# Layer 1 of a two-layer transformer on one core: the gate's exponential on another engine, a table load in another place, two experts' matmuls in another place

## The chip, the cores and the metric

The kernel runs on one core of one Trainium2 chip. Its time is the device time of one execution in microseconds (us); the runs shown are several executions of the same program. The core has five engines with queues of their own, executed in order: TensorE (PE in the profile; PEld is its weight load), VectorE (DVE), ScalarE (ACT), GpSimd (POOL) and SyncE (SP), which here only issues transfers. Engines wait for each other through semaphores.

## The reference, cut to what matters

Input is x of 8 sequences x 128 tokens x 256 features. Layer 0 is causal attention, then a feed-forward block with attention and eight experts of its own; layer 1 is attention with a paged cache (8 heads of 32), then a mixture of experts in which every expert is computed densely. The change is in layer 1:

```python
logits = xf @ gate_w                                    # 8 experts
top_logits, top_idx = top_k(logits, 2)
gates = sum(one_hot(top_idx) * softmax(top_logits))     # two are not zero
h = gelu(einsum('nd,edh->neh', xf, w1) + b1)            # 8 experts, 128 wide
routed = einsum('ne,ned->nd', gates, einsum('neh,ehd->ned', h, w2) + b2)
shared = gelu(xf @ shared_w1 + shared_b1) @ shared_w2 + shared_b2
x = x + routed + shared
```

The softmax over two numbers is computed as one exponential of their difference e = exp(second - first), then 1/(1+e) and e/(1+e).

## The kernel before, in words

Everything is float32. `program` runs stages one after the other: layer 0 by pairs of sequences (A_run), routing and experts of layer 0 (B, C), the projections of layer 1 (D), and stage F, which is layer 1's attention and experts. Only F is touched by the change; GpSimd's part of F begins in `F_pool`.

**Steps.** F goes by pairs of sequences, four of them. Step `it` (from -1 to 3) does the experts of pair `it` and, interleaved with them, the attention of pair `it + 1`. So the first step has attention alone, the next three (steps 0, 1 and 2) have both, and the last (step 3) has experts alone. In the trace a step begins where the gate's logits are computed: steps 0, 1 and 2 begin at 638.70, 678.69 and 718.69 us, step 3 at 758.57 us.

**Attention of a pair.** It has four parts m (two sequences by two groups of heads), each in two halves u. `pe_scores` (L1649) computes the scores, `dve_l1_max` (L1829, L1834) masks them and finds the row maxima, `act_l1_exps` (L1984) takes the exponentials, `dve_l1_inv` (L1840) the inverse sums, GpSimd scales by them (`l1_scale`, L1598; VectorE for the first pair), `pe_probsT` (L1660) transposes, VectorE and ScalarE copy a half each from PSUM (`dve_probsT` L1856, `act_probsT` L1990), and `pe_values` (L1674) multiplies with the values. After two parts a sequence s is complete: VectorE copies it ("O", L1863), `pe_att_out` (L1683) applies the output matrix, ScalarE copies the result (`act_att_out`, L1994), `pe_att_T` (L1691) transposes it, VectorE copies it as ("XT", s) into xnT (L1863). xnT is the input of the gate and of the experts.

**Gate and experts of a pair.** `pe_gate_logits` (L1701) makes 8 logits for each token. `dve_gates` is a chain of 20 small VectorE operations: a copy of the logits (L1876), 12 that find the two largest and their difference (`top2`, L947 to L957), then ScalarE's exponential (L1999), three that make the two probabilities (L962 to L964), three that make the gates (L1881 to L1883). Meanwhile `pe_hidden` computes the hidden layers: four uses ("H", 0) to ("H", 3) of two experts each (L1711) and the shared layer "SH" (L1717); for each use ScalarE takes two Gelus (`act_experts`, L2004 and L2008). Then `pe_shared` transposes the gates and makes the shared output (L1726 to L1735), which VectorE takes at L1893, and `pe_expert` (L1743) computes the second matrix of each expert, which VectorE accumulates with its gate (`dve_expert`, L1906).

**PSUM banks.** Each use has a fixed bank, listed where Fa and Fm are made. The use "H" 0, 1, 2, 3, SH, gatesT, SY, expert 0 to expert 7 alternate between banks 6 and 7. So the matmuls of ("H", 2) wait until ScalarE has taken the Gelus of ("H", 0) out of bank 6, and ("H", 0) of the next step waits until VectorE has taken expert 7 out of bank 6. `claim` is TensorE's wait for a bank, `filled` a reader's wait for TensorE, `drained` a wait until the reader is done.

**Order.** It is written out by hand for each engine in `F_pe`, `F_dve`, `F_act` and `F_pool`. ScalarE has one table of functions loaded at a time; the compiler puts an ACT_TABLE_LOAD ahead of the first function that the loaded table lacks. A step on ScalarE is: the gate's Exp, ten Gelus, then Exps and copies of the attention.

## Time and profile before

| | |
|---|---|
| median of three runs | 790.78 us (787.40 to 794.75) |
| the profiled execution | 787.86 us, of it span 786.0 us |
| stage F's steps 0, 1, 2 | 39.99, 40.00, 39.88 us |
| step 3 with the final store | 27.43 us |
| TensorE busy | 648.3 us, 82% of the span |
| VectorE, ScalarE, GpSimd busy | 486.5, 308.4, 263.7 us |

The span is what the profiler saw from the first to the last instruction; the time has 1.86 us more around it. A row of the timeline gives the start, the duration, engine and line, output<-inputs, the shape, the count of records merged, and in brackets how long the engine stood idle before it and what released it. A float32 matmul leaves two records. Matmuls overlap each other in the pipeline, so the time of many is read from start to start. PEclk is the granted clock of TensorE: 1.00 is its full level (2.4 GHz), 0.50 the lower one (1.2 GHz).

### The profile page before, as it was taken

Reading aid. Unit: us, or ns where it says so; the run is one execution under the profiler, and the core shown is the slowest. Engines: PE = TensorE matmul, PEld = TensorE weight load, DVE = VectorE, ACT = ScalarE, POOL = GpSimd, SP = SyncE. Lnnn points to the kernel's source line nnn. Section 1 sums busy time; section 2 is a strip of 40 time slices with the busy share of each in tenths; the row PEclk is TensorE's granted clock in tenths of the full one; section 3 lists DMA queues with packets and bytes.
Section 4 is the critical chain, followed back from the end, with each engine's and each line's share of the span. In section 5 each row is a group of like instructions: output and inputs, shape, how many; then the busy total and the mean of one; then the engine's idle time right before and its main releaser. Section 6 shows DMA issues by size and latency. Waiting matters only on the chain.

```text
span 786.0 us, 11789 instructions
## 1 busy us (share of the span) xinstructions
PE 648.3 (82%) x3226; PEld 466.9 (59%) x3227; DVE 486.5 (62%) x1720; ACT 308.4 (39%) x996; POOL 263.7 (34%) x259
## 2 busy tenths in 40 slices
PE   5778798989998899889629999998444779798987
PEld 4446676666767677667415666565333457576765
DVE  3524886388855887556526777877285646565554
ACT  2515674376635764455211111111121535353531
POOL 0314653252223331611277778000707003131310
PEclk9579999999999999999859999999695699999999
DMA  8899000100000000204553221110321000000000
GB/s 298 289 386 336 1 2 0 14 2 1 2 28 0 0 0 0 90 2 146 174 157 101 56 60 50 44 49 28 93 68 52 10 1 1 14 2 14 0 15 14
DMA packets 45155, 51.14 MB, mean 65 GB/s; under 512 B 8326, under 2 KB 37770, under 8 KB 44849
## 3 DMA queue, kind: packets, MB, share of 16 engines
q1 hardware_dynamic: 39504, 43.09, 16.8%
q0 software_dynamic: 4896, 6.47, 3.1%
q10 hardware_dynamic: 704, 0.99, 0.4%
q8 instruction: 21, 0.34, 0.2%
q14 instruction: 30, 0.24, 0.1%
HBM read 34.91 MB, written 16.52 MB: 65 GB/s over the span
## 4 chain that ended last, share of the span: by engine, by line
PE 44%; issue 23%; DVE 14%; POOL 9%; ACT 8%; DMA 2%; POOLq 0%; DVEq 0%; SPq 0%; ACTq 0%
PE bank L1121 10%; PE bank L1156 5%; POOL swapped L863 3%; PE bank L412 3%; PE bank L1711 3%; PE bank L1743 2%; POOL kv_new L868 2%; PE bank L435 2%; ACT experts_w_w L1984 2%; PE bank L446 2%; PE bank L1674 1%; PE bank L308 1%; DVE experts_w_w L1906 1%; PE bank L336 1%; PE bank L1147 1%
## 5 line engine op out<-in xcount | busy, mean ns | idle before, releaser
L1121 PE MATMUL bank<-experts_w_w,xT 128*128 x184 | 88.7, 607 | 2.1 <-DVE xT L1163 2.1
L863 POOL TENSOR_TENSOR swapped<-swapped,const 128x512 f32<-128x512 f32 x40 | 51.0, 1279 | 96.9 <-ACT swapped L808 96.7
L412 PE MATMUL bank<-normedT,ffn_wq_wo 128*128 128x256 f32 x256 | 64.9, 402 | 0.0
L1598 POOL TENSOR_TENSOR experts_w_w<-experts_w_w,ffn_row_inv 128x512 f32<-128x512 f32 x24 | 24.7, 1039 | 116.0 <-DVE ffn_row_inv L1840 116.0
L773 ACT ACTIVATE probs<-probs,neg_max 128x128 f32<-128x128 f32 x128 | 49.8, 390 | 32.1 <-DVE neg_max L552 30.8
L868 POOL TENSOR_TENSOR kv_new<-kv_new,kv_old 128x512 f32<-128x512 f32 x32 | 33.3, 1039 | 85.3 <-DVE kv_old L713 85.3
L446 PE MATMUL bank<-ffn_wq_wo,ffn_oT 128*128 128x256 f32 x256 | 61.2, 382 | 0.7 <-ACT ffn_oT L849 0.7
L412 PEld LDWEIGHTS bank<-normedT,ffn_wq_wo 128*128 128x128 f32 x256 | 50.2, 201 | 13.1 <-issue 6.6
L773 ACT ACTIVATE kv_new<-kv_new,kv_old 128x128 f32<-128x128 f32 x128 | 49.8, 390 | 18.0 <-DVE kv_old L575 17.5
L446 PEld LDWEIGHTS bank<-ffn_wq_wo,ffn_oT 128*128 128x128 f32 x256 | 46.2, 190 | 7.7 <-ACT ffn_oT L849 2.2
L1121 PEld LDWEIGHTS bank<-experts_w_w,xT 128*128 128x128 f32 x184 | 33.8, 195 | 27.8 <-issue 26.7
L435 PE MATMUL bank<-probsT,ffn_v 128*128 128x512 f32 x64 | 33.8, 610 | 14.1 <-DVE probsT L579 14.1
L1156 PE MATMUL bank<-ffn_wq_wo,probsT 128*128 x184 | 43.7, 380 | 1.3 <-DVE probsT L1178 1.3
L807 ACT ACTIVATE swapped<-bank 64x512 f32<-64x512 f32 x40 | 23.7, 593 | 52.0 <-PE bank L412 39.1
L424 PEld LDWEIGHTS bank<-ffn_kT,ffn_qT 128*128 128x128 f32 x256 | 33.7, 194 | 13.9 <-DVE ffn_qT L631 7.1
L424 PE MATMUL bank<-ffn_kT,ffn_qT 128*128 128x128 f32 x256 | 34.6, 279 | 7.3 <-DVE ffn_qT L631 7.3
L1197 ACT ACTIVATE cond_v_masked<-bank 128x256 f32<-128x256 f32 x23 | 8.8, 383 | 79.9 <-PE bank L1156 79.9
L1093 POOL DMA_INDIRECT kv_old<-in_v_blocks,cache_rows x32 | 36.8, 1150 | 9.8 <-issue 9.8
L1984 ACT ACTIVATE experts_w_w<-experts_w_w,neg_max 128x256 f32<-128x256 f32 x64 | 31.7, 496 | 20.2 <-DVE neg_max L1834 20.2
L624 DVE TENSOR_TENSOR ffn_qT<-bank,const 128x512 f32<-128x512 f32 x32 | 21.9, 688 | 27.5 <-ACT swapped L808 27.5
L1315 POOL DMA_INDIRECT experts_w_w<-expert_rows,results_of_tokens x16 | 16.8, 1048 | 61.9 <-DMA expert_rows<-cond_v_masked 57.3
L639 DVE TENSOR_TENSOR probs<-probs,ffn_row_inv 128x512 f32<-128x512 f32 x32 | 36.8, 1152 | 1.1
(264 smaller groups left out, 1491.8 us busy)
## 6 DMA issues: line engine op xcount, KB each, us to landing
routed_rows<-kv_old SPq DMA_DIRECT2D x17, 512.0 KB, 7.5
experts_w_w<-in_w SPq DMA_DIRECT2D x16, 512.0 KB, 9.6
ffn_wq_wo<-in_w SPq DMA_DIRECT2D x8, 512.0 KB, 6.0
x_in<-routed_rows SPq DMA_DIRECT2D x23, 128.0 KB, 2.1
expert_rows<-cond_v_masked SPq DMA_DIRECT2D x23, 128.0 KB, 1.7
ffn_wq_wo<-in_wq SPq DMA_DIRECT2D x1, 2048.0 KB, 11.6
ffn_wq_wo<-in_wo SPq DMA_DIRECT2D x1, 2048.0 KB, 16.8
x_in<-in_x SPq DMA_DIRECT2D x4, 256.0 KB, 4.7
```

The costliest lines, as they stand in the source:

```text
L412: last = nc.tensor.matmul(b[:, i * 256:(i + 1) * 256], w, xnT[:, k, :], start=(k == 0), stop=(k == KC - 1))
L424: last = te.matmul(b[:, i * P:(i + 1) * P], fqT[:, g % 2, i, s * P:(s + 1) * P], fkT[:, g, s * P:(s + 1) * P], start=True, stop=True)
L435: te.matmul(b[:, :], fv[:, s, g * FHD:(g + 1) * FHD], probsT[:, n % 2, :], start=True, stop=True).then_inc(full_sem(Af, ("fO", n)), 1)
L446: last = te.matmul(bank[7][:, s * 256:(s + 1) * 256], foT[:, n % 2, i * P:(i + 1) * P], wo[:, 4 * g + i, :], start=(n == 0 and i == 0), st ...
L639: v.tensor_tensor(pr, pr, finv[:, n % 3, :].unsqueeze(2).broadcast_to([P, 4, P]), ALU.mult)\
L773: last = a.activation(x, x, ACT.Exp, bias=nmax[:, n % 3, i:i + 1], scale=scale, accum_out=sums(n, i))
L863: g.tensor_tensor(sw, sw, sin_b.unsqueeze(1).broadcast_to([P, 4, P]), ALU.mult).then_inc(sin_ready, 1)
L868: g.tensor_tensor(pr, pr, cinv[:, n % 3, :].unsqueeze(2).broadcast_to([P, 4, P]), ALU.mult)\
L1093: nc.gpsimd.indirect_dma_start(out=kv_old[:, b, at + i * HD1:at + (i + 1) * HD1], out_offset=None, in_=rows, in_offset=bass.IndirectOffset ...
L1121: last = te.matmul(b[:, :], rowsT[:, k % 2, q, :], w13[:, w, bass.ds(e, 1), q, :], start=(q == 0), stop=(q == KC - 1))
L1156: last = te.matmul(b[:, 0:256], hidT[:, k % 2, q, :], w2e[:, bass.ds(e, 1), q, :], start=(q == 0), stop=(q == F0 // P - 1))
L1984: last = a.activation(x, x, ACT.Exp, bias=neg_max[:, r, h:h + 1], scale=256.0 ** -0.5, accum_out=fsum[:, r, h:h + 1])
```

## The change

Four edits, all in stage F.

1. The gate's exponential is no longer an ACTIVATE of ScalarE but a power on GpSimd, e ** difference, with a tile `euler` filled once with 2.71828. It waits for the same VectorE step (12 of the gate) and raises the same semaphore. In GpSimd's queue it stands ahead of the scalings of the pair that follows, and one more stands at the end.
2. At the end of each step's attention ScalarE takes a Gelu of one column (b1_s) into a scratch tile.
3. `pe_gate_logits` waits for ("XT", 1) only ahead of the second sequence's matmuls, no longer ahead of the first's.
4. TensorE's experts 6 and 7 stand elsewhere; on VectorE expert 7 stands elsewhere.

```diff
+        def pool_gate_exp(it):
+            pool, g = nc.gpsimd, nc.gpsimd
+            pool.wait_ge(gate_step, it * GATE_STEPS + 12)
+            g.tensor_tensor(pexp[:, 1, 0:2], euler[:, :], pexp[:, 0, 0:2], ALU.pow).then_inc(gate_exp, 1)
...
         def F_pool():
...
-            for i in range(1, PAIRS):
+            g.memset(euler[:, :], 2.718281828459045).then_inc(euler_ready, 1)
+            pool.wait_ge(euler_ready, 1)
+            for i in range(1, PAIRS + 1):
+                pool_gate_exp(i - 1)
+                if i == PAIRS:
+                    break
...
         def pe_gate_logits(i):
-            for s in range(2):
-                drained(pe, Fa, i, ("XT", s))
+            drained(pe, Fa, i, ("XT", 0))
             b = claim(Fa, i, "logit")
             for s in range(2):
+                if s == 1:
+                    drained(pe, Fa, i, ("XT", 1))
...
         def act_experts(it):
-            act.wait_ge(gate_step, it * GATE_STEPS + 12)
-            a.activation(pexp[:, 1, 0:2], pexp[:, 0, 0:2], ACT.Exp).then_inc(gate_exp, 1)
...
                 act_att_out(i, 1)
+                nc.scalar.activation(gelu_scratch[:, :], b1_s[:, 0:1], ACT.Gelu)
```

What the moves do to the queues of step 1 is seen in the built programs. First TensorE, before, from the transposes of part 2 on (L1660 transposes of the probabilities, L1683 output matrix, L1674 values, L1743 an expert, L1691 transposes of the attention's output, L1649 scores of the next pair, L1701 logits, L1711 hidden layers; a row counts matmuls, not records):

```order
L1660 MATMUL bank<-const,experts_w_w 128x128 x8
L1683 MATMUL bank<-ffn_oT,attn_rowsT 128x256 x2
L1674 MATMUL bank<-probsT,kv_old 32x256 x2
L1674 MATMUL bank<-probsT,kv_new 32x256 x2
L1743 MATMUL bank<-ffn_wk_wv,experts_w_w 128x256 x2
L1660 MATMUL bank<-const,experts_w_w 128x128 x8
L1691 MATMUL bank<-const,cond_out 128x128 x2
L1743 MATMUL bank<-ffn_wk_wv,experts_w_w 128x256 x2
L1674 MATMUL bank<-probsT,kv_old 32x256 x2
L1674 MATMUL bank<-probsT,kv_new 32x256 x2
L1649 MATMUL bank<-ffn_wq_wo,ffn_qT 128x256 x4
L1683 MATMUL bank<-ffn_oT,attn_rowsT 128x256 x2
```

The same place on TensorE now (the lines have moved: L1674 transposes of the probabilities, L1697 output matrix, L1688 values, L1758 an expert, L1705 transposes of the output, L1663 scores):

```order
L1674 MATMUL bank<-const,experts_w_w 128x128 x8
L1697 MATMUL bank<-ffn_oT,attn_rowsT 128x256 x2
L1758 MATMUL bank<-ffn_wk_wv,experts_w_w 128x256 x2
L1688 MATMUL bank<-probsT,kv_old 32x256 x2
L1688 MATMUL bank<-probsT,kv_new 32x256 x2
L1674 MATMUL bank<-const,experts_w_w 128x128 x8
L1705 MATMUL bank<-const,cond_out 128x128 x2
L1688 MATMUL bank<-probsT,kv_old 32x256 x2
L1688 MATMUL bank<-probsT,kv_new 32x256 x2
L1663 MATMUL bank<-ffn_wq_wo,ffn_qT 128x256 x4
L1697 MATMUL bank<-ffn_oT,attn_rowsT 128x256 x2
L1758 MATMUL bank<-ffn_wk_wv,experts_w_w 128x256 x2
```

Expert 6 has moved from behind the values of part 2 to ahead of them, expert 7 from ahead of the values of part 3 to behind the second output matrix, that is, ahead of the last transposes.

On VectorE, the end of the same step now (L1879 the copies of XT(0), O(1) and XT(1); L1845 masks and maxima of the next pair's part 0; L1922 expert 7; L1892 the copy of the logits; rows of the accumulators are among them):

```order
L1879 COPY normedT<-bank 128x2x128
L1922 SCALAR_TENSOR_TENSOR experts_w_w<-bank,experts_w_w 128x256 x2
L185 MEMSET carrier 1x1
L1845 ISA experts_w_w,row_max<-bank,experts_w_w 128x256
L1845 ISA row_max 128x1
L1845 ISA experts_w_w,row_max<-bank,experts_w_w 128x256
L1845 ISA row_max 128x1
L1850 TENSOR_SCALAR neg_max<-row_max 128x2
L1892 COPY experts_w_w<-bank 128x16
```

Expert 7 stood before between the copies of XT(0) and O(1); now it stands behind the copy of XT(1), and the maxima of half 1 and the whole gate chain stand behind it.

On ScalarE, before, from the last copies of a step's attention to the Exps of the next (L1990 and L1994 copies, L1999 the gate's Exp, L2004 and L2008 Gelus, L1984 Exps):

```order
L1990 ACTIVATE probsT<-bank 128x512
L1994 ACTIVATE cond_out<-bank 128x256
L1999 ACTIVATE route_exp<-route_exp 128x2
L2004 ACT_TABLE_LOAD
L2004 ACTIVATE experts_w_w<-bank,ffn_oT 128x256 x8
L2008 ACTIVATE experts_w_w<-bank,ffn_oT 128x256 x2
L1984 ACT_TABLE_LOAD
L1984 ACTIVATE experts_w_w,ffn_row_sum<-experts_w_w,neg_max 128x256 x8
```

The same place on ScalarE now:

```order
L2006 ACTIVATE probsT<-bank 128x512
L2010 ACTIVATE cond_out<-bank 128x256
L2054 ACT_TABLE_LOAD
L2054 ACTIVATE gelu_scratch<-ffn_oT 128x1
L2018 ACTIVATE experts_w_w<-bank,ffn_oT 128x256 x8
L2022 ACTIVATE experts_w_w<-bank,ffn_oT 128x256 x2
L2000 ACT_TABLE_LOAD
L2000 ACTIVATE experts_w_w,ffn_row_sum<-experts_w_w,neg_max 128x256 x8
```

The number of table loads is the same. The Gelu table's load no longer stands behind the gate's exponential, and nothing stands between it and the copy of ("Y", 1).

## Rows read from the trace of the kernel before

**Rows 1.** The page's first line.

```profile
span 786.0 us, 11789 instructions
```

**Rows 2.** Windows, two whole steps, then two-us pieces: busy by engine, PEclk, DMA.

```profile
678.69:718.69 40.00, 35.13 (x203) 25.87 (x203) 23.33 (x102) 17.85 (x51) 8.23 (x8) 1.00 0.02 8
718.69:758.57 39.88, 35.78 (x194) 26.47 (x195) 22.27 (x94) 17.85 (x51) 8.23 (x8) 0.96 0.02 8
...
720.00:722.00 2.00, 2.00 (x6) 1.64 (x6) 1.64 (x10) 0.00 (x0) 0.00 (x0) 0.50 0.00 0
...
760.00:762.00 2.00, 2.00 (x7) 1.61 (x6) 1.66 (x11) 0.00 (x0) 0.00 (x0) 0.56 0.00 0
```

**Rows 3.** Timeline of TensorE: logits and hidden layers of steps 1, 2, 3.

```profile
678.69 1.03 PE L1701 MATMUL bank<-ffn_oT,normedT 128*128 128x8 f32 x8 [0.56 <-issue]
679.58 3.70 PE L1711 MATMUL bank<-normedT,cond_weights 128*128 128x256 f32 x16
684.86 3.72 PE L1711 MATMUL bank<-normedT,cond_weights 128*128 128x256 f32 x16 [1.57 <-ACT experts_w_w L2004]
688.41 1.89 PE L1717 MATMUL bank<-normedT,ffn_kT 128*128 128x256 f32 x8
...
719.87 5.08 PE L1711 MATMUL bank<-normedT,cond_weights 128*128 128x256 f32 x16
725.14 3.72 PE L1711 MATMUL bank<-normedT,cond_weights 128*128 128x256 f32 x16 [0.19 <-ACT experts_w_w L2004]
...
759.46 8.99 PE L1711 MATMUL bank<-normedT,cond_weights 128*128 128x256 f32 x32
768.29 1.89 PE L1717 MATMUL bank<-normedT,ffn_kT 128*128 128x256 f32 x8
```

**Rows 4.** Timeline of ScalarE: start of step 1's experts, end of its attention.

```profile
682.45 0.20 ACT L1999 ACTIVATE route_exp<-route_exp 128x2 f32<-128x2 f32 x1 [4.87 <-DVE route_exp L957]
682.67 1.28 ACT L2004 ACT_TABLE_LOAD   x1
683.96 1.57 ACT L2004 ACTIVATE experts_w_w<-bank,ffn_oT 128x256 f32<-128x256 f32 x4
...
712.99 0.60 ACT L1990 ACTIVATE probsT<-bank 128x512 f32<-128x512 f32 x1 [2.94 <-PE bank L1660]
717.19 0.38 ACT L1994 ACTIVATE cond_out<-bank 128x256 f32<-128x256 f32 x1 [3.60 <-PE bank L1683]
```

**Rows 5.** Timeline of TensorE: the tail of step 1.

```profile
709.96 0.62 PE L1674 MATMUL bank<-probsT,kv_old 128*32 128x256 f32 x4 [1.66 <-DVE probsT L1856]
...
711.92 1.04 PE L1660 MATMUL bank<-const,experts_w_w 128*128 128x128 f32 x8
...
713.97 0.63 PE L1674 MATMUL bank<-probsT,kv_old 128*32 128x256 f32 x4
...
717.72 0.41 PE L1691 MATMUL bank<-const,cond_out 128*128 128x128 f32 x2 [0.57 <-ACT cond_out L1994]
718.69 1.33 PE L1701 MATMUL bank<-ffn_oT,normedT 128*128 128x8 f32 x8 [0.56 <-issue]
```

**Rows 6.** Timeline of VectorE: step 1's gate chain (ends), expert 7, copy of XT(1).

```profile
679.76 0.17 DVE L1876 COPY experts_w_w<-bank 128x16 f32<-128x16 f32 x1 [0.27 <-PE bank L1701]
...
683.77 0.17 DVE L1883 TENSOR_TENSOR experts_w_w<-experts_w_w 128x16 f32<-128x16 f32 x1
...
714.08 0.87 DVE L1906 SCALAR_TENSOR_TENSOR experts_w_w<-bank,experts_w_w 128x256 f32<-128x256 f32 x2 [0.15 <-PE bank L1743]
...
718.16 0.42 DVE L1863 COPY normedT<-bank 128x256 f32<-128x256 f32 x1 [1.06 <-PE bank L1691]
```

**Rows 7.** GpSimd: one scaling of the timeline, and two groups by line.

```profile
710.06 1.04 POOL L1598 TENSOR_TENSOR experts_w_w<-experts_w_w,ffn_row_inv 128x512 f32<-128x512 f32 x1 [0.42 <-DVE ffn_row_inv L1840]
...
L876 POOL TENSOR_TENSOR rstd<-mean_squares,neg_half 128x1 f32<-128x1 f32 x8 | 5.4, 670 | 53.8 <-ACT mean_squares L800 53.8
L863 POOL TENSOR_TENSOR swapped<-swapped,const 128x512 f32<-128x512 f32 x40 | 51.0, 1279 | 96.9 <-ACT swapped L808 96.7
```

More of the change, by code:

```diff
@@ L1587, in program @@
         GATE_STEPS = 17
+        euler = sb("euler", [P, 2])
+        gelu_scratch = sb("gelu_scratch", [P, 1])
+        euler_ready = sem("euler_ready")
         def nth(i, m, u):
@@ L1786, in F_pe @@
                     pe_att_out(i, 0)
+                if moe:
+                    pe_expert(it, 6)
+                if att:
                     pe_values(i, 2)
@@ L1790, in F_pe @@
                     pe_kT(7)
-                if moe:
-                    pe_expert(it, 6)
                 if att:
@@ L1795, in F_pe @@
                     pe_att_T(i, 0)
-                if moe:
-                    pe_expert(it, 7)
-                if att:
                     pe_values(i, 3)
@@ L1802, in F_pe @@
                     pe_att_out(i, 1)
+                if moe:
+                    pe_expert(it, 7)
+                if att:
                     pe_att_T(i, 1)
@@ L1958, in F_dve @@
                     dve_att_rows(i, "XT", 0, xnT)
-                if moe:
-                    dve_expert(it, 7)
                 if att:
@@ L1965, in F_dve @@
                     dve_att_rows(i, "XT", 1, xnT)
-                    if i + 1 < PAIRS:
-                        dve_l1_max(i + 1, 0, 1)
+                if moe:
+                    dve_expert(it, 7)
+                if att and i + 1 < PAIRS:
+                    dve_l1_max(i + 1, 0, 1)
         def dve_kT(n):
```

## The prediction

> **What bounds the kernel now.** I read the page first. The span is 786.0 us [rows 1]. The change touches stage F alone, 147 us of the span, so I then asked for the windows of its steps. A full step takes 40.0 us and TensorE is busy for 35.1 of them, VectorE for 23.3, ScalarE for 17.9, GpSimd for 8.2 [rows 2]. TensorE sets the pace, and what can be won are its 5 us of gaps a step, and what it loses at the lower clock. The clock is 1.00 over the whole of step 1 and 0.96 over step 2. The two-us windows show where: 0.50 at 720 to 722 us, and 0.56 at 760 to 762, both in the hidden layers at the start of a step [rows 2]. The third view is TensorE's timeline, whose brackets name the gaps: 1.57 us in the middle of the hidden layers, for ScalarE's Gelu [rows 3], and in the tail 1.66 ahead of the values of part 2, 0.57 ahead of the last transposes and 0.56 ahead of the logits [rows 5]. Their sum is 4.4 of the 5 us.
>
> The gap of 1.57 has its cause in ScalarE's timeline. ScalarE waits 4.87 us for VectorE's difference, takes the gate's Exp at 682.45 (0.20 us), loads the Gelu table (1.28 us) and begins the Gelus at 683.96 [rows 4]. The first hidden use was full long before: 16 records of two uses take from 679.58 to about 683.1, so one use takes 1.8 us and ("H", 0) was ready at about 681.4.
>
> **Edits 1 and 2, the hidden layers.** In rows 3 the 16 records from 684.86 to 688.41 give 0.222 us from start to start. With no wait, the third use would begin at 679.58 + 16 x 0.222 = 683.13 and not at 684.86: 1.73 us less. Is ScalarE in time? It needs the table before ("H", 0) is full, and then 0.85 us for two Gelus (half of the 1.57 for four, and its overlap) against TensorE's 1.8 us a use, so it keeps up. The table load now follows the last copy of the attention (717.19 + 0.38 in the old times) and costs 1.28 plus some 0.2 for the one-column Gelu. In the new times worked out below the copy ends at 716.27, the load and the small Gelu at 717.75, and the first use is full at 718.5 + 1.8 = 720.3. So the load is hidden with 2.5 us to spare, at no cost.
>
> On the price of a load the Trainium skill (ScalarE: Activation LUTs, "What ACT_TABLE_LOAD costs") says 1.28 us for the load plus 1.38 us of drain, 2.66 in all. The trace differs: the first Gelu starts 0.01 us after the 1.28 end [rows 4]. By the page's price the cover would be 1.1 us and not 2.5, and the sum would be the same.
>
> The saving by step: step 0 and step 1 have the clock at 1.00, 1.73 us each (step 0 repeats the pattern of step 1 and is as long). In step 2 the logits take 1.18 us from start to start against 0.89, and the first 16 records 5.27 us (719.87 to 725.14, where 0.19 is waiting) against 3.55 [rows 3, 5]: 2.01 us in all are lost, 1.8 of them by the clock. In step 3, 32 records take 8.83 us (759.46 to 768.29) against 32 x 0.222 = 7.10: 1.73 us, all of it by the clock, since TensorE was slow enough never to wait. So at full clock the hidden layers give 1.73 + 1.73 + 2.01 + 1.73 = 7.2 us; if both low stretches stay where they are, they give 3.7.
>
> Does the low clock stay? Before it fell in step 2 (between the logits at 718.69 and the window at 720) TensorE had no gap longer than 1.66 us, and several short ones [rows 5]; the same tail ahead of step 1 was followed by no fall. Fewer gaps speak for a full clock, and I take that, with the other end (3.5 us less) kept for the range. The Trainium skill (TensorE: Matmul & The Clock Gate, "A second HAM failure mode: psum-queue depth-cycling") describes a kernel whose many short idles between groups of matmuls made the clock swing. The trace agrees in kind. By that rule the closed gaps bring the full clock back, and the sum is the 7.2; if it does not hold here, 3.7.
>
> **The exponential on GpSimd.** The trace has no power of two columns. The nearest rows are the power of one column, 0.67 us on average (L876), and a plain product of 512 columns, 1.28 us (L863) [rows 7]; below, ScalarE's 0.20. I take 0.8 us with hand-overs of 0.1 each, so the gate chain is 0.6 us longer than with ScalarE. The chain also begins behind expert 7 and one maximum on VectorE (below). It starts at about 719.45 and reaches the difference after 2.69 us as before (679.76 to 682.45 [rows 4, 6]), at 722.1. The power is seen at 723.1, and the six operations behind it take 1.3 us as before (682.65 to 683.94), to 724.4. It is needed by the transposes of the gates, behind 40 records (8.9 us) and the scores (1.1), at about 728.4. Slack is 4 us, so this edit costs nothing. GpSimd itself is idle there for 20 us; its next scalings come later.
>
> **Edit 4, the tail, replayed in the times of step 1.** Up to 708.3 nothing changes. Expert 6 (4 records, 4 x 0.222 = 0.9) now runs within the 1.66 us gap and the values of part 2 still begin at 709.96, since VectorE's copy sets them. The transposes of part 3 begin at 711.0 and not 711.92. They need GpSimd's scaling, which ends at 711.10 [rows 7], for their second half only, which comes at 711.46. They end at about 711.9. ScalarE's copy (0.60) then runs from 711.93 to 712.53 and not from 712.99, and the values of part 3 begin 0.14 after it, at 712.67 and not 713.97: 1.30 us earlier. Half a us of gap opens there, since expert 7 no longer fills it. Scores and output matrix follow without a gap as before, and the output is ready for ScalarE 3.2 us after the values begin (713.97 to 717.19): at 715.87. Its copy ends at 716.27. Expert 7 fills this wait and ends at 716.8, 0.4 later than the transposes could have begun. They begin at 716.80 and not 717.72, and end at about 717.2. VectorE copies XT(1) at 717.22.
>
> Edit 3: the first half of the logits (4 of 8 records, 0.5 us) runs beside this copy, and the second ends at about 718.2. But now a new wait is last. ("H", 0) uses bank 6, which expert 7 held. VectorE reaches it behind the copy of XT(1): 717.22 + 0.35 + 0.88 = 718.45 [durations in rows 6], so the hidden layers begin at 718.5. Before, at full clock, they would have begun at 718.69 + 0.89 = 719.58. The tail gives 1.08 us, three times: 3.2 us. Without the new wait it would be 1.35. Queued behind expert 7 on VectorE are the maxima of half 1 and the gate chain, whose slack was counted above. In the first step (attention alone) edit 3 gives its 0.5 us.
>
> The bounds of the tail: at best the 1.35 without the new wait. At worst the values of part 3 gain nothing, because a copy is late for another reason. Then expert 7 ends at 718.1 in place of a start of the transposes at 717.72, VectorE reaches it at 719.75, and the hidden layers begin at 719.8 against 719.58: 0.2 us lost a step.
>
> **The sum.** 7.2 + 3.2 + 0.5 = 10.9 us. In the profiled execution's own time: 787.86 - 10.9 = 777.0. The median of the runs stands 2.92 above it, so 790.78 - 10.9 = 779.9, and this is what I predict.
>
> **The rivals.**
> *The clock stays low at the start of a step, or falls at another.* For: it did in two of four steps with the same matmuls, and the logits and transposes around it stay thin work. Against: the gaps shrink. It costs 1.7 to 1.8 us for each stretch: with one 781.7, with two 783.4.
> *The tail does not move, its gap only changes place.* For: VectorE's copies set the values of parts 2 and 3, and expert 7 adds a wait for bank 6. Against: the transposes of part 3 wait for nothing later than 711.1. Then the hidden layers give 7.2 and edit 3 in the first step 0.5, and the tails lose 0.6: 790.78 - 7.1 = 783.7.
> *The hidden layers keep their wait,* because the Gelus are held by something else. Against: ScalarE's only entries ahead of them were the Exp and the load. Then 790.78 - 3.7 = 787.1.
> *Slower: the power on GpSimd becomes the bound.* Its place is the gate chain, its price all that goes beyond the 4 us of slack, in four steps. It costs from a power of 0.8 + 4 = 4.8 us on, and eats the 10.9 us at 4.8 + 10.9 / 4 = 7.5 us. At 9.5 us it would give 790.78 - 10.9 + 4 x 4.7 = 798.7. For it: nobody here has run a power with this operand, and the rows of L876 spread. Against: both rows are below 1.3 us.
>
> **How the numbers follow.** The forecast (full clock, tail moves) has 0.50; low clock in one or two stretches 0.27; the tail stays 0.12; the hidden wait stays 0.07; GpSimd 0.04. A measurement of this kernel tells about 1%, or 7.9 us, from no change; faster by more than that is below 782.9. It takes in the forecast and most of the one-stretch case, and half of those at 783: 0.70. Within 1%: 0.26. Slower 0.04. The range goes down to 774.5, where the tail gives its 1.35 and the runs fall as the profiled execution did (787.86 - 12 = 775.9, less some), and up to 786.5, which takes in both low stretches and the tail that stays.
>
> **What would show it.** Right: in the profile after, no idle ahead of the third hidden use; the Gelus begin at once behind the first; the load runs at the end of the step; values of part 3 begin 2.7 us after those of part 2 and not 4.0; steps of 37.2 us (40.0 - 1.73 - 1.08), and 25.7 for the last. GpSimd's power under 1.3 us. A small gap ahead of the first hidden use, ended by VectorE's expert 7. Wrong: granted clock of 0.5 at a step's start, a gap ahead of the gates' transposes ended by VectorE, or a load that delays the first Gelu.

## The result and the profile after

The changed kernel takes 780.03 us (median of four runs, 778.28 to 781.42), the kernel before in the same comparison 790.16 us (787.40 to 794.75). The ratio is 0.9871, with a 95% interval from 0.9827 to 0.9915: 10.1 us, 1.3%, less. The forecast was 779.9. Every ratio with an interval, here and below, leaves out runs over 1.5% above the fastest of their kernel; that is one run in all, gelu_only's longest (792.08 us), which is also its profiled one.

The page's first line:

```profile
span 776.4 us, 11795 instructions
```

The span is 9.6 us shorter. To see where, I cut stage F at two marks of each step: the first record of the hidden layers (L1711 before, L1726 now) and the first record of the shared layer (L1717, L1732). The windows of the four hidden stages (first mark to second) of the changed kernel, columns as in [rows 2]:

```profile
639.39:648.07 8.68, 8.68 (x35) 7.34 (x35) 3.51 (x22) 2.52 (x6) 0.73 (x1) 0.80 0.00 0
678.04:685.05 7.01, 7.01 (x32) 6.19 (x33) 3.98 (x24) 2.52 (x6) 0.69 (x1) 1.00 0.11 37
715.02:722.03 7.01, 7.01 (x32) 6.19 (x33) 3.98 (x24) 2.52 (x6) 0.69 (x1) 1.00 0.12 40
751.59:758.60 7.01, 7.01 (x32) 6.19 (x33) 3.13 (x19) 2.52 (x6) 0.69 (x1) 1.00 0.11 39
```

The same windows of the kernel before:

```profile
639.58:648.42 8.84, 7.26 (x34) 6.09 (x34) 3.27 (x19) 3.89 (x8) 0.00 (x0) 1.00 0.00 0
679.58:688.41 8.83, 7.25 (x34) 6.08 (x34) 3.26 (x19) 3.89 (x8) 0.00 (x0) 1.00 0.01 2
719.87:728.70 8.83, 8.64 (x33) 7.08 (x34) 3.25 (x19) 3.90 (x8) 0.00 (x0) 0.84 0.01 2
759.46:768.29 8.83, 8.83 (x35) 7.26 (x35) 3.26 (x19) 4.00 (x8) 0.00 (x0) 0.81 0.00 0
```

The hidden stage before is 8.83 us long four times, whether TensorE is at full clock and waits (7.25 us busy) or at the lower clock and does not (8.83 busy). Now it is 7.01 at full clock and never waits; in the one stage that ran at the lower clock it is 8.68. The rest of a step (shared layer to the next hidden layers, 685.05 to 715.02 in step 1 now) went from 31.16 to 29.97 in steps 0 and 1 (of the 31.46 that step 1 took before, 0.29 us is what the low clock cost the logits of step 2), and in step 2 from 30.76 to 29.56.

TensorE's timeline of the changed kernel, the tail of step 1 and the head of step 2; it answers to [rows 3, 5]:

```profile
704.79 1.03 PE L1758 MATMUL bank<-ffn_wk_wv,experts_w_w 128*128 128x256 f32 x4
706.60 0.63 PE L1688 MATMUL bank<-probsT,kv_old 128*32 128x256 f32 x4 [0.79 <-DVE probsT L1872]
707.06 0.60 PE L1688 MATMUL bank<-probsT,kv_new 128*32 128x256 f32 x4
707.59 1.09 PE L1674 MATMUL bank<-const,experts_w_w 128*128 128x128 f32 x8
708.52 0.38 PE L1705 MATMUL bank<-const,cond_out 128*128 128x128 f32 x2
709.46 0.62 PE L1688 MATMUL bank<-probsT,kv_old 128*32 128x256 f32 x4 [0.56 <-ACT probsT L2006]
...
711.51 1.13 PE L1697 MATMUL bank<-ffn_oT,attn_rowsT 128*128 128x256 f32 x4
712.48 1.03 PE L1758 MATMUL bank<-ffn_wk_wv,experts_w_w 128*128 128x256 f32 x4
713.34 0.38 PE L1705 MATMUL bank<-const,cond_out 128*128 128x128 f32 x2
713.56 0.51 PE L1716 MATMUL bank<-ffn_oT,normedT 128*128 128x8 f32 x4
714.24 0.61 PE L1716 MATMUL bank<-ffn_oT,normedT 128*128 128x8 f32 x4 [0.17 <-DVE normedT L1879]
715.02 7.17 PE L1726 MATMUL bank<-normedT,cond_weights 128*128 128x256 f32 x32 [0.17 <-DVE experts_w_w L1922]
```

The 1.66 us gap ahead of the values of part 2 is 0.79, expert 6 having gone into it. The transposes of part 3 follow the values at once. Between the values of part 2 and of part 3 lie 2.86 us and not 4.01. The gaps of 0.57 and 0.56 ahead of the last transposes and the logits have become 0 and 0.17 (the 0.17 ahead of the second half of the logits). Two new ones have opened: 0.56 ahead of the values of part 3, where expert 7 stood, ended by ScalarE's copy, and 0.17 ahead of the hidden layers, ended by VectorE's expert 7 (L1922). Within the hidden layers there is none.

In the first step, which has attention alone, only edit 3 acts. TensorE's last transposes and first hidden records there, before:

```profile
637.73 0.41 PE L1691 MATMUL bank<-const,cond_out 128*128 128x128 f32 x2 [0.57 <-ACT cond_out L1994]
...
639.58 3.70 PE L1711 MATMUL bank<-normedT,cond_weights 128*128 128x256 f32 x16
```

and now:

```profile
638.00 0.41 PE L1705 MATMUL bank<-const,cond_out 128*128 128x128 f32 x2 [0.57 <-ACT cond_out L2010]
...
639.39 8.84 PE L1726 MATMUL bank<-normedT,cond_weights 128*128 128x256 f32 x32
```

From the one to the other it is 1.85 us before and 1.39 now: 0.46 less.

ScalarE's timeline over the end of step 0's attention and the hidden layers of step 1; it answers to [rows 4]:

```profile
675.70 0.39 ACT L2010 ACTIVATE cond_out<-bank 128x256 f32<-128x256 f32 x1 [3.36 <-PE bank L1697]
676.10 1.28 ACT L2054 ACT_TABLE_LOAD   x1
677.39 0.20 ACT L2054 ACTIVATE gelu_scratch<-ffn_oT 128x1 f32<-128x1 f32 x1
680.07 0.84 ACT L2018 ACTIVATE experts_w_w<-bank,ffn_oT 128x256 f32<-128x256 f32 x2 [2.48 <-PE bank L1726]
```

The load runs while TensorE is in expert 7 and the logits, and ScalarE then waits 2.48 us for the first hidden use: the Gelus are now set by TensorE. GpSimd's power and VectorE's operation behind it (timelines of the two engines):

```profile
718.50 0.69 POOL L1625 TENSOR_TENSOR route_exp<-euler,route_exp 128x2 f32<-128x2 f32 x1 [10.76 <-DVE route_exp L957]
...
719.30 0.17 DVE L962 TENSOR_SCALAR route_probs<-route_exp 128x2 f32<-128x2 f32 x1 [0.88 <-POOL route_exp L1625]
```

VectorE waits 0.88 us for it, where it waited 0.34 for ScalarE's Exp.

The sum behind the first hidden record: 4 x 1.82 (hidden) + 3 x 1.2 (rest) = 10.9 us, plus 0.3 that the low clock had cost step 2's logits, less 1.67 for the low clock in step 0 now, less 0.1 in the last rest (17.71 to 17.80). From the first hidden record to the end of the span it is 146.42 before and 137.01 after: 9.4 us. The 0.46 us of the first step lies ahead of that mark and is not in these sums.

### The profile page after: what moved, and what is told of

It reads as the page before. It is cut to its first block, busy times and chain, and to the rows that moved or that the text cites. A ratio compares the mean times of both kernels' runs of the same rounds, so it can differ in the third digit from the quotient of the medians.

```text
span 776.4 us, 11795 instructions
## 1 busy us (share of the span) xinstructions
PE 646.2 (83%) x3226; PEld 467.7 (60%) x3227; DVE 487.6 (63%) x1720; ACT 309.1 (40%) x996; POOL 266.5 (34%) x264
## 4 chain that ended last, share of the span: by engine, by line
PE 45%; issue 23%; DVE 14%; POOL 9%; ACT 7%; DMA 2%; DVEq 0%; POOLq 0%; SPq 0%; ACTq 0%
PE bank L1121 10%; PE bank L1156 5%; PE bank L1726 4%; POOL swapped L863 4%; PE bank L412 3%; POOL kv_new L868 2%; PE bank L435 2%; ACT experts_w_w L2000 2%; PE bank L1758 2%; DVE experts_w_w L1922 2%; PE bank L446 2%; PE bank L1688 2%; PE bank L1147 1%; PE bank L336 1%; PE bank L360 1%
```

## The experiments

Twelve kernels ran. The table has, from each profile, the hidden stage (first hidden record to shared layer) and the rest of the step behind it for steps 0 to 3, worked out from the starts on TensorE's timeline; the last rest is the end of the kernel. "F" is from the first hidden record to the span's end. It is the best measure for small differences, because what lies ahead of that record differs from run to run: in the profiles it starts anywhere between 634.69 and 644.66 us. F still has the clock in it: the two profiles of the changed kernel, and the two of the kernel before, differ in it by 1.7 and 2.8 us, nearly all of it in the hidden stages at the lower clock and the logits ahead of them. The medians come from several comparisons, so they are not to be set against each other to the microsecond; the kernel before took 790.16 us (4 runs) in the one with `after`, 789.55 (24) in that of gelu_only, tail_only, no_preload and preload_exp_act, 790.02 (17) in that of pow4, pow11, split7 and after_again, 786.49 (1) in that of hidden_again and before_again, 785.73 (1) in that of no_logit_split and e7_back. Each ratio is taken within its own.

| kernel | step 0 | step 1 | step 2 | step 3 | F | median us (runs) |
|---|---|---|---|---|---|---|
| before | 8.84+31.16 | 8.83+31.46 | 8.83+30.76 | 8.83+17.71 | 146.42 | 790.16 (4) |
| before_again | 8.83+31.17 | 8.83+31.57 | 9.94+31.29 | 9.81+17.77 | 149.21 | 788.84 (1) |
| after | 8.68+29.97 | 7.01+29.97 | 7.01+29.56 | 7.01+17.80 | 137.01 | 780.03 (4) |
| after_again | 6.99+29.97 | 7.01+29.97 | 7.01+29.56 | 7.01+17.79 | 135.31 | 776.59 (1) |
| gelu_only | 8.68+31.16 | 6.99+31.15 | 8.68+31.56 | 9.49+17.73 | 145.44 | 784.53 (7) |
| hidden_again | 8.68+31.16 | 6.99+31.16 | 6.99+30.76 | 6.99+17.78 | 140.51 | 777.12 (1) |
| tail_only | 8.93+29.97 | 9.39+29.98 | 9.39+29.55 | 8.52+17.80 | 143.53 | 788.57 (12) |
| no_preload | 6.99+29.97 | 7.01+29.96 | 7.01+29.55 | 7.02+17.78 | 135.29 | 778.61 (6) |
| preload_exp_act | 8.92+29.97 | 11.05+29.97 | 11.03+29.56 | 8.52+17.78 | 146.80 | 789.20 (12) |
| pow4 | 6.99+29.96 | 7.02+29.97 | 7.01+29.56 | 7.01+17.80 | 135.32 | 777.63 (4) |
| pow11 | 6.99+33.19 | 7.01+33.51 | 7.01+33.08 | 7.01+19.14 | 146.94 | 788.98 (10) |
| split7 | 6.99+29.54 | 6.99+29.54 | 6.99+29.15 | 6.99+17.72 | 133.91 | 777.83 (6) |
| no_logit_split | 8.50+30.12 | 6.99+30.12 | 6.99+29.71 | 6.99+17.79 | 137.21 | 783.42 (1) |
| e7_back | 6.99+29.78 | 6.99+29.79 | 6.99+29.37 | 6.99+17.77 | 134.67 | 776.81 (1) |

### gelu_only: the exponential and the load alone

The changed kernel with `F_pe`, `F_dve` and the logits' waits of before:

```diff
-            drained(pe, Fa, i, ("XT", 0))
+            for s in range(2):
+                drained(pe, Fa, i, ("XT", s))
...
```

> Edits 1 and 2 alone (power on GpSimd, Gelu taken at the end of the attention); TensorE's and VectorE's orders and the logits' wait are those of before. My theory: the 1.57 us wait ahead of the third hidden use goes, 1.8 us a step from the first hidden record to the shared layer, four times, so 7.2 us less than before at full clock (about 783), 3.7 less if the low clock stays in two steps. The tail keeps its 40.0 - 7.0 = 33 us length from shared layer to next hidden layer. Rival (the hidden wait stays, another engine ends it): 0 to 1 us less.

784.53 us, ratio 0.9933 (0.9902 to 0.9963). The hidden wait is gone: the 32 records run without a gap, 6.99 us at full clock. The rest of the step is 31.16 as before. But only one of four hidden stages had the full clock in the profiled execution, which is the longest of its seven:

```profile
722.64 8.84 PE L1725 MATMUL bank<-normedT,cond_weights 128*128 128x256 f32 x32
```

With that the stage is 8.68 long, 0.15 less than with the wait. Step 0 of hidden_again (the same kernel without the one-column Gelu) shows the same 8.68 at the lower clock, and its other three stages 6.99. So the expectation for the hidden layers holds, and what edit 1 gives hangs on the clock: 1.84 us a step at full clock, 0.15 at the lower one.

### tail_only: the logits' wait and the experts' places alone

The changed kernel with the exponential on ScalarE again, and none on GpSimd:

```diff
         def act_experts(it):
...
+            act.wait_ge(gate_step, it * GATE_STEPS + 12)
+            a.activation(pexp[:, 1, 0:2], pexp[:, 0, 0:2], ACT.Exp).then_inc(gate_exp, 1)
...
-                nc.scalar.activation(gelu_scratch[:, :], b1_s[:, 0:1], ACT.Gelu)
```

> Edits 3 and 4 alone; the gate's exponential stays on ScalarE and the Gelu table is loaded behind it. My theory: the tail gives its 1.2 us a step, but the gate chain on VectorE now starts 0.76 us after the first hidden record and not 0.18 (expert 7 and one maximum stand ahead of it), so the Exp, the load and the first Gelu come 0.6 us later by TensorE's clock and the wait ahead of the third hidden use grows from 1.57 to about 2.15 us. Left over: 0.6 us a step, 2 to 2.5 us less than before in all, about 788. Rival (the parts simply add up, 10.1 measured less 7.2): 3 to 4 us less.

788.57 us, ratio 1.0004 (0.9976 to 1.0031): no measured gain by the times. The trace shows the theory's mechanism. TensorE, step 1:

```profile
678.87 1.35 PE L1723 MATMUL bank<-normedT,cond_weights 128*128 128x256 f32 x5 [0.17 <-DVE experts_w_w L1919]
...
684.71 3.72 PE L1723 MATMUL bank<-normedT,cond_weights 128*128 128x256 f32 x16 [2.11 <-ACT experts_w_w L2017]
```

The rest of the step is at 29.97, 1.19 us shorter, and the wait has grown from 1.57 to 2.11, so that the hidden stage is 9.39 and 0.56 of the 1.19 is given back. Steps 0 to 2 gain 1.1, 0.9 and 0.65 us and the last 0.2; F is 143.5, 2.9 us less than in the profile of the kernel before. The times do not bear that out: their interval allows at most 0.24%, 1.9 us, and the 2 to 2.5 us expected lie just outside it. Why they show less than the trace is open. The two halves of the change are not additive: the experts' new places pay fully only once ScalarE no longer waits for VectorE's gate chain.

### no_preload: without the one-column Gelu

```diff
-                nc.scalar.activation(gelu_scratch[:, :], b1_s[:, 0:1], ACT.Gelu)
```

> The changed kernel without the one-column Gelu (edit 2 undone). Theory A: the table load needs no call of its own; it stands in ScalarE's queue ahead of the first Gelu and is not held by that Gelu's wait, so it starts right behind the copy of Y(1) as in the changed kernel: same time, about 780, no wait ahead of the third hidden use. Theory B: the load starts only when the first Gelu's wait is over (as the Exp load at the start of stage F seemed to do, 608.34 us behind VectorE's maximum): first Gelu 1.28 us behind the full bank, 1.28 + 0.85 against TensorE's 1.78 a use, a wait of 0.4 us in each of four steps, 1.6 us more, about 781.6.

778.61 us, ratio 0.9874 (0.9844 to 0.9904), and F within 0.02 us of after_again's. ScalarE at the end of step 1's attention:

```profile
714.90 0.38 ACT L2010 ACTIVATE cond_out<-bank 128x256 f32<-128x256 f32 x1 [3.36 <-PE bank L1697]
715.30 1.28 ACT L2018 ACT_TABLE_LOAD   x1
719.27 0.84 ACT L2018 ACTIVATE experts_w_w<-bank,ffn_oT 128x256 f32<-128x256 f32 x2 [2.69 <-PE bank L1726]
```

Theory A: the load that the compiler puts ahead of the first Gelu is not held by that Gelu's wait and starts 0.02 us behind the copy, in all four steps. Edit 2 gives nothing. What had held the load before was the Exp in front of it in the queue. One load behaves otherwise, in every kernel here: the one ahead of the first Exp of stage F starts only when VectorE's maximum has come, after 3.5 us of idle time. The kernel before:

```profile
608.34 1.28 ACT L1984 ACT_TABLE_LOAD   x1 [3.50 <-DVE neg_max L1834]
```

That is as Theory B has it. What differs there is open, so a load has to be looked up in the trace before it is called free.

### preload_exp_act: the one-column Gelu, but the Exp on ScalarE

```diff
         def act_experts(it):
...
+            act.wait_ge(gate_step, it * GATE_STEPS + 12)
+            a.activation(pexp[:, 1, 0:2], pexp[:, 0, 0:2], ACT.Exp).then_inc(gate_exp, 1)
```

> The changed kernel with the exponential back on ScalarE, but the one-column Gelu kept (edit 1 undone): a Gelu load, an Exp load and a Gelu load again ahead of the Gelus. My theory: the Exp's own load and the second Gelu load stand in line; the Gelus begin about 6 us behind the first hidden record, TensorE waits about 3.5 us ahead of the third hidden use, and the kernel is slower than before: 780 + 4 x 3.5 = 794. If the Exp's load is done before its wait ends, 1.28 less a step: 789. Rival (the table loads were not what held the Gelus): same as the changed kernel, 780.

789.20 us, ratio 0.9986 (0.9956 to 1.0016), the expectation's second number; its first, 794 with a wait of 3.5 us, was a miss. ScalarE, step 1:

```profile
680.64 1.28 ACT L2053 ACT_TABLE_LOAD   x1
681.94 0.20 ACT L2053 ACTIVATE gelu_scratch<-ffn_oT 128x1 f32<-128x1 f32 x1
682.14 1.28 ACT L2012 ACT_TABLE_LOAD   x1
686.01 0.20 ACT L2012 ACTIVATE route_exp<-route_exp 128x2 f32<-128x2 f32 x1 [2.59 <-DVE route_exp L957]
686.24 1.28 ACT L2017 ACT_TABLE_LOAD   x1
```

Two loads run before the Exp's operand has come and cost nothing; the third stands behind the Exp, and TensorE waits 2.11 us, as in tail_only. So here the number of loads does not matter, only whether one stands behind a late operand. F is 3.3 us longer than tail_only's, because behind this gap the clock fell in steps 1 and 2 (16 records in 5.38 and 5.35 us in place of 3.72), which it did not in tail_only. With edit 2 alone the wait stays; edit 1 removes it.

### pow4 and pow11: a longer gate chain

In pow11 the range is 10.

```diff
+            for _ in range(3):
+                g.tensor_tensor(pow_scratch[:, it, _, :], euler[:, :], pexp[:, 0, 0:2], ALU.pow)
             g.tensor_tensor(pexp[:, 1, 0:2], euler[:, :], pexp[:, 0, 0:2], ALU.pow).then_inc(gate_exp, 1)
```

> The changed kernel with three more powers of two columns ahead of the gate's on GpSimd (3 x 0.69 = 2.1 us more in the gate chain of each step; their results go to a scratch tile). In the changed kernel the gates are ready at 720.3 us and the transposes that need them start at 724.9, so the slack is 4.5 us. My theory: 2.1 us vanish in it, time as the changed kernel, 780. Rival (the gate chain is already the bound somewhere, so each us on GpSimd counts): 2.1 x 4 = 8 us more, 788.

> The same with ten more powers: 6.9 us more. My theory: 4.5 us of it vanish, 2.4 us a step stay in three steps and some 2.1 in the last, about 9 us more than the changed kernel, 789; in the trace a gap of 2.4 us opens ahead of the transposes of the gates. Rival (slack of the gate chain larger than 7 us): 780. Rival (no slack): 10 x 0.69 x 4 = 28 us more.

pow4: 777.63 us, ratio 0.9876 (0.9837 to 0.9914), F 135.32 against after_again's 135.31. Three more powers vanish. pow11: 788.98 us, ratio 0.9983 (0.9957 to 1.0009). GpSimd, step 1:

```profile
683.42 6.55 POOL L1627 TENSOR_TENSOR pow_scratch<-euler,route_exp 128x2 f32<-128x2 f32 x10 [10.76 <-DVE route_exp L957]
689.93 0.69 POOL L1628 TENSOR_TENSOR route_exp<-euler,route_exp 128x2 f32<-128x2 f32 x1
```

and TensorE, the transposes of the gates and the shared layer's second matrix:

```profile
691.98 0.44 PE L1744 MATMUL bank<-const,experts_w_w 128*128 128x128 f32 x2 [2.07 <-DVE experts_w_w L1902]
692.25 1.66 PE L1750 MATMUL bank<-ffn_kT,experts_w_w 128*128 128x256 f32 x4
```

Ten powers add 6.5 us, and a gap of 2.07 opens. The transposes now start 3.21 us behind the scores (688.77 to 691.98) and not 1.06 (723.86 to 724.92 in the changed kernel), 2.15 later: the slack is about 4.4 us. The rest of the step is longer not by 2.15 but, in steps 0 to 2, by 3.2 to 3.5 us, and behind this gap the clock is low: the four records of L1750 take 1.66 us in place of 1.03, and the granted clock of the window from 690 to 698 us is 0.79. In the last step a gap of 2.25 us was followed by no low clock, and that step is 1.35 us longer. That the median meets the 789 expected is partly chance: the expectation had 9 us on top of 780, and F shows 11.6 us, while pow4, in the same comparison, took 777.6. The window:

```profile
690.00:698.00 8.00, 6.01 (x20) 4.75 (x21) 4.36 (x23) 5.17 (x17) 2.66 (x3) 0.79 0.00 0
```

### e7_back and no_logit_split: the pieces of the tail

In e7_back `pe_expert(it, 7)` and `dve_expert(it, 7)` stand in their old places:

```diff
                     pe_att_T(i, 0)
+                if moe:
+                    pe_expert(it, 7)
+                if att:
                     pe_values(i, 3)
...
```

> The changed kernel with expert 7 in its old place on TensorE (ahead of the values of part 3) and on VectorE; expert 6, the exponential and the logits as changed. My theory: its 0.87 us fill the 0.56 us gap there and overrun it by 0.3; the last transposes then wait for ScalarE's copy again (0.12 us less than they wait for expert 7 now), and the 0.17 us wait for bank 6 goes. 0.3 - 0.12 - 0.17: as the changed kernel within 0.1 us, the rest of a step 29.9 to 30.1. So the tail's gain would be expert 6's alone. Rival (each moved expert gives its half of 1.2 us): 30.5 to 30.6.

The rest of a step is 29.78, shorter than in the changed kernel by 0.19. TensorE, step 0's tail:

```profile
674.01 1.13 PE L1697 MATMUL bank<-ffn_oT,attn_rowsT 128*128 128x256 f32 x4
675.70 0.41 PE L1705 MATMUL bank<-const,cond_out 128*128 128x128 f32 x2 [0.57 <-ACT cond_out L2010]
675.95 0.51 PE L1716 MATMUL bank<-ffn_oT,normedT 128*128 128x8 f32 x4
676.63 0.61 PE L1716 MATMUL bank<-ffn_oT,normedT 128*128 128x8 f32 x4 [0.17 <-DVE normedT L1879]
677.10 7.15 PE L1726 MATMUL bank<-normedT,cond_weights 128*128 128x256 f32 x32
```

The 0.57 gap is open again, yet the hidden layers follow the logits at once, without the wait for bank 6. The 29.9 to 30.1 expected were a miss by a little, and the term that was off is that wait: I took the 0.17 us of its bracket, but from the second half of the logits to the hidden layers it is 0.47 us here (676.63 to 677.10) and 0.78 in the changed kernel (714.24 to 715.02), so it costs 0.31. The 1.38 us that the rest of a step gains here against the kernel before divide into 0.91 between the values of part 2 and of part 3 (4.01 to 3.10 us), which is expert 6's move, and 0.46 from the last transposes to the hidden layers (1.86 to 1.40), which is edit 3. Moving expert 7 as well costs 0.2 us a step. This variant is one profile; its F, 134.67, is 0.64 below after_again's.

In no_logit_split both halves of the logits wait for the copy of XT(1):

```diff
-            drained(pe, Fa, i, ("XT", 0))
+            for s in range(2):
+                drained(pe, Fa, i, ("XT", s))
             b = claim(Fa, i, "logit")
             for s in range(2):
-                if s == 1:
-                    drained(pe, Fa, i, ("XT", 1))
```

> The changed kernel with edit 3 undone (both halves of the logits wait for the copy of XT(1)). The copy lets the logits start at 677.26 in the changed kernel's step 1; all eight records then take 0.89 from start to start, to 678.15, and the hidden layers start at 678.04 there because of bank 6. My theory: 0.1 us a step lost in steps 1 to 3 (rest of a step 30.1 in place of 29.97), since the wait for bank 6 covers the other 0.4; 0.5 us in the first step. Rival (edit 3 is worth its 0.5 us in every step): 30.5.

30.12 and 29.71 against 29.97 and 29.56: 0.15 us a step, as expected, because the wait for bank 6 covers the rest of edit 3's gain. The 0.15 and the wait's 0.31 add up to the 0.46 that edit 3 gives where bank 6 does not hold it. The logits start later, but the hidden layers then have no wait:

```profile
682.03 1.03 PE L1715 MATMUL bank<-ffn_oT,normedT 128*128 128x8 f32 x8 [0.56 <-issue]
682.91 7.15 PE L1725 MATMUL bank<-normedT,cond_weights 128*128 128x256 f32 x32
```

### split7: expert 7 in two halves

TensorE's and VectorE's part of expert 7 is cut in two, and as in no_preload the one-column Gelu is left out. TensorE's order:

```diff
                     pe_att_T(i, 0)
+                    if moe:
+                        pe_expert(it, 7, 0)
                     pe_values(i, 3)
...
                 if moe:
-                    pe_expert(it, 7)
+                    pe_expert(it, 7, 1 if att else None)
```

> The changed kernel without the one-column Gelu, and expert 7 cut in two: its first half stands on TensorE in the 0.56 us gap ahead of the values of part 3 (and is taken by VectorE ahead of the copy of O(1)), its second half where expert 7 stands now. My theory: 0.44 us of TensorE's work moves into a gap, the last transposes start 0.1 us earlier (then ScalarE's copy is what they wait for), and VectorE is done with bank 6 0.44 us earlier, so the 0.17 us gap ahead of the hidden layers goes: 0.3 to 0.4 us a step, 1 us in all, less than the spread of the runs; 778 by the median, 0.3 to 0.4 us a step in the trace. Rival (VectorE's extra instruction delays the copy of O(1)): the same or 0.3 us a step longer.

777.83 us, ratio 0.9859 (0.9818 to 0.9901). The intervals of this and of no_preload overlap, so the times do not tell them apart. The trace does: the rest of a step is 29.54 against 29.97, 0.43 us less, and F is 133.91, the shortest of all. TensorE, step 0's tail:

```profile
675.10 0.59 PE L1761 MATMUL bank<-ffn_wk_wv,experts_w_w 128*128 128x256 f32 x2
675.83 0.41 PE L1706 MATMUL bank<-const,cond_out 128*128 128x128 f32 x2
...
676.75 0.61 PE L1717 MATMUL bank<-ffn_oT,normedT 128*128 128x8 f32 x4 [0.17 <-DVE normedT L1887]
677.22 5.00 PE L1727 MATMUL bank<-normedT,cond_weights 128*128 128x256 f32 x22
```

Half an expert fits each gap, and the wait for bank 6 is gone. The last transposes start 1.70 us behind the output matrix (674.13 to 675.83), as in e7_back.

### after_again, hidden_again, before_again: the clock

after_again is the changed kernel once more, before_again the one before, and hidden_again is gelu_only without the one-column Gelu.

> The changed kernel once more, for its clock at the hidden layers. Where the clock is full, 32 records take 7.0 us from the first hidden record to the shared layer, where it is low 8.7. My theory (closed gaps in the tail keep the clock up): at most 1 of 4 hidden stages low, as in the first profile. Rival (the low stretches come at an instant of their own, whatever the gaps): 2 of 4, as before.

> Edit 1 alone with the old tail, without the one-column Gelu, for the clock. In the first such profile 3 of 4 hidden stages were at the low clock. If the tail's gaps set it: 2 to 4 of 4 low again, 783 to 787 us. Rival: as often as in the changed kernel, 0 or 1.

> The kernel before once more, for the clock: 2 of 4 hidden stages at the low clock as in its first profile, and the low clock costs little there, since TensorE would wait 1.57 us in the same place: steps of 40 us at either clock.

after_again: no hidden stage low. hidden_again: one, step 0's; the expectation of two to four (and of 783 to 787 us) was a miss, the rival held in this one profile. before_again: three of four low (granted clock 0.81, 1.00, 0.70, 0.71), where two were expected. In two of them the stage took 9.94 and 9.81 us, so the low clock is not always free there; I had expected that it was.

The tally over all profiles, by the granted clock of each hidden stage: in steps 1 to 3 behind the old tail, 6 of 12 stages were low (before 2, before_again 2, gelu_only 2, hidden_again 0; without gelu_only 4 of 9). Behind the new tail or its variants, with no wait inside the stage (after, after_again, no_preload, pow4, pow11, split7, e7_back, no_logit_split), 0 of 24. Step 0 follows the first step's tail, which hardly differs between the kernels: low in 6 of the 14 profiles, with either kernel. The two kernels with the new tail and a wait inside the stage are not in this count: preload_exp_act, with a gap of 2.11 us there, was low in the second half of two stages of the three, tail_only, with the same gap, in none. So closing the tail's gaps goes together with a full clock behind it; two counts show that, not a run in which the gaps alone were varied. The stages of one profile need not be independent, and the profiles come from several chips: by profiles it is three of four against none of eight.

## Why the prediction was right, by its steps

- *TensorE paces, with 4.4 us of named gaps a step.* Right, with one addition: in steps 0 and 1 the hidden layers' 1.82 us is the closed wait, but in steps 2 and 3 the profile before had 0.19 us and no wait there, and low clocks (0.84, 0.81). There the 1.82 came because the clock was full afterwards. The prediction said so ("all of it by the clock"); it is the least certain part of the gain.
- *Hidden layers 1.73 us a step.* Measured 1.82 (8.83 to 7.01). The 0.222 us from start to start was read over the 16 records behind the wait; over 32 records without one it is 7.01 / 32 = 0.219. Gelu_only and hidden_again show the mechanism alone.
- *Edit 2.* The time was right, the reason not: I counted the load as moved by edits 1 and 2 together. No_preload shows that edit 1 moves it alone, and preload_exp_act that edit 2 does not. The cover of 2.5 us was measured as 2.48. The 2.66 us with drain of the Trainium skill (ScalarE: Activation LUTs, "What ACT_TABLE_LOAD costs") are not seen: the next instruction starts 0.01 us after the 1.28.
- *The power at 0.8 us, slack 4 us.* 0.69 us; pow11 measures the slack as about 4.4, pow4 shows that 2 us more are free. The rival of a bound on GpSimd was priced at one us a step for each us beyond the slack. That was too low: in pow11 2.15 us beyond it went with 3.5 us in steps 1 and 2, where the clock was low behind the gap.
- *The tail at 1.08 us a step.* Measured 1.19 to 1.20, by two errors that partly cancel. The values of part 3 came 1.15 us nearer to those of part 2 and not 1.30. And expert 7 delays the last transposes by 0.14 us and not 0.4: they start 1.83 us behind the output matrix (711.51 to 713.34), and in e7_back, where nothing lies between, 1.69 (674.01 to 675.70). The wait for bank 6 came where it was forecast; the forecast priced it at 1.35 - 1.08 = 0.27 us, and from start to start it costs 0.31, though its bracket says 0.17. What the replay did not ask is whether expert 7's move pays at all: e7_back says it costs 0.2.
- *The clock.* I forecast full in all steps, and one of four stages was low in the profiled run, 1.67 us. The three that the new tail precedes were full here and in every later profile without a wait inside the stage. The "one or two stretches" rival came true for step 0, whose tail the change leaves almost as it was. Its price, 1.7 to 1.8, was right: 1.67.
- *Edit 3 in the first step.* 0.5 forecast, 0.46 measured.
- *The rest.* "The tail does not move" and "the hidden wait stays" fell at once by the rows shown.
- *The sum.* That 780.03 lies 0.1 us from 779.9 is luck. Term against term the trace gives 7.6 for the hidden layers with step 2's logits (7.2 forecast), 3.6 for the tails (3.2), 0.5 for the first step (0.5): 11.6 and not 10.9. The one low stage, which the forecast did not have, takes 1.67 off. And the forecast started from 790.78, where the kernel before has 790.16 in the comparison. The profiles of after_again, no_preload and pow4, equal in F within 0.03 us, have no hidden stage at the lower clock; the times of the three are 776.6 to 778.6.
- *The chances.* 0.70 for faster by over 1%: the ratio is 1.3% down, with an interval from 0.85% to 1.7%, so that it is over 1% is likely and not certain.

## What to carry to other kernels

A table load that the compiler inserts was, in the steps of this kernel, not held by the wait of the instruction it serves, but by every instruction ahead of it in the queue: look for the one whose operand is late, move that to another engine, and the load can hide itself. Look in the trace whether it does; the load at 608.34 us did wait. Two waits that hide each other (here the hidden layers' and the tail's, through the gate chain) must be priced together; by the times one half alone gave 0% (at most 0.24%) and the other 0.7% (0.4 to 1.0%), both 1.3% (0.85 to 1.7%); by the trace the tail's half alone gives back 0.56 of its 1.19 us a step. When work is moved into a gap, follow the buffer that it holds until its next user, and cut the work to the size of the gap: expert 7 filled one gap, overran it, and made a new wait at bank 6, while its two halves fit.

## What had not been expected of the hardware

- The low clock and a wait can hide one another: the hidden stage took 8.83 us at granted clocks of 1.00, 0.84 and 0.81 in one profile. A kernel with fewer waits feels the clock more: 7.0 against 8.7.
- A gap of 2.07 us went with 3.5 us more in pow11's steps 1 and 2, with a low clock behind it; a gap of 2.25 us in its last step and those of 2.11 us in tail_only were followed by none.
- The bracket of a wait is not its cost: the wait for bank 6 shows 0.17 us and costs 0.31 from start to start.
- What lies ahead of the first hidden record, the same code in all kernels but for edit 3, differed by 10 us between profiles (634.69 to 644.66), 7.8 us of it already at the first table load of stage F (603.46 in hidden_again, 611.29 in gelu_only). That is as much as the whole change, and is why a median of a few runs tells less here than the marks of one stage.
